# First batch's scores from products of 32 rows, two units at a time in four banks; the second deep layer's weights looked at by ScalarE

## The chip, the cores and the metric

The kernel runs on one core of a Trainium2 chip. The metric is the device time of one launch in microseconds; the median of the runs counts. Each engine (TensorE, VectorE, ScalarE, GpSimd, and SyncE, which issues most transfers) runs its own list of instructions in order, and waits on semaphores that others raise.

## The reference

```python
B, S, E = x.shape                                   # 8, 512, 256; 16 heads of 16
q, k, v = heads(layernorm(x) @ qkv_w.T)
q = q * cos + rotate_half(q) * sin                  # k likewise
scores = einsum('bhqd,bhkd->bhqk', q, k) * scale
# a key counts where j <= i and (i // 64 == j // 64, or i < 4 or j < 4, or |i - j| <= 128)
x = x + (softmax(where(mask, scores, min)) @ v) @ out_w.T
h = layernorm(x)
h = silu(h @ w1.T * s1) * (h @ w2.T * s2)           # 256 -> 1024, weights in (-1, 0, 1)
h = gelu(h @ h1.T * t1);  h = gelu(h @ h2.T * t2)   # 1024 -> 1024, exact gelu
x = x + (h @ w3.T) * s3                             # 1024 -> 256
```

All inputs are float32.

## The kernel before

Eight batches of 512 rows go through in rounds. In round r the feed-forward part of batch r runs (`gated`, then the two deep layers and the down layer) and, in the same steps, the attention of batch r+1 and the normalization, projections and rotation of batch r+2 (`beside_attention`). Round -1 is the opening: attention of batch 0 and preparation of batch 1, with nothing of a feed-forward part beside them. It lasts from about 24 to 117 us. In it TensorE also has to be told whether all feed-forward weights fit a short number format, so that two products with a split operand replace a full float32 product; for that the low halves of the weight words are looked at.

Attention goes by units: a tile of 128 queries (four of them, i) and four heads (four groups, g), so 16 units, n = 4 i + g, and one step of the loop per unit, with four further steps at the end. In step n:
- TensorE: scores of unit n, transposes of the exponentials of unit n-2 (`turn_cur` for the tile's own keys, `turn_prev` for the keys before), at even n the weighted values of units n-4 and n-3, then pieces of other batches: layer-norm transposes (steps 4, 5), q and k projections of batch 1 (steps 6 to 9), output projections of batch 0 (`out_projection`, steps 7, 11, 15), and global scores.
- VectorE: rotation of a projection (`rotary`, steps 7 to 10), masked minima of unit n from the score banks (`masked_min`, four instructions with their reads), the copy of unit n-2's transposes (`keep_cur`), and sums, statistics and splits.
- ScalarE: exponentials of unit n (four instructions), the copy `keep_prev` of unit n-2, copies for batch 1, and looks (`check_weights`).
- GpSimd: the masked queries of unit n+2 (`mask_queries`), casts of staged weights, the second half of each rotation, small copies, reciprocal roots.

The order on each engine is the order of this code; nothing is scheduled otherwise. Only batch 0 takes its scores from masked queries: a product with 128 rows contracts over eight heads at once, and the queries of the other seven are zeroed, so each of the four heads of a unit has its own masked copy of the queries, 128 x 512 elements a unit. The scores of a unit lie in banks 2 and 3, two heads in each. `s_free` counts the halves of units that VectorE has read; the scores of unit n wait until unit n-1 is read. `s_done` counts written halves. Later batches take other stacks (`Qs`, `Ks`) and are not touched.

The looks: ScalarE sums the low halves of 2048 words a look (`check_weights`, seven times). The eight slots of the second deep layer are first combined into slot 0 by VectorE, one slot a step (`look_at_late`, seven times, steps 5 to 11), and then summed by ScalarE in a last, shorter look (step 12). TensorE adds the result in step 15 (`low_found`), and reads it as a branch after step 15. SP loads the second deep layer into the staging area after four looks and four casts (`h2_staged`), and waits for all looks before it copies the residual (`copy_x1`).

## Time and profile before

| | us |
|---|---|
| median of 3 runs | 1118.82 (1117.05 to 1120.84) |
| profiled execution | 1120.17 |
| its span, first to last instruction | 1118.40 |
| TensorE busy, whole span | 1080.8 (97%) |
| VectorE, ScalarE, GpSimd busy | 636.9, 715.0, 485.5 |
| mean granted TensorE clock | 0.994 of 2.4 GHz |

The profile draws the end of a product by a model, and neighbours overlap, so a busy TensorE can still have slack; how long a run of products takes is better read from start to start. A float32 product shows as two records, each with a weight load. Idle time counts only where something on the path stood behind it.

### The profile page before, as it was taken

Reading aid. Unit: us, or ns where it says so; the run is one execution under the profiler, and the core shown is the slowest. Engines: PE = TensorE matmul, PEld = TensorE weight load, DVE = VectorE, ACT = ScalarE, POOL = GpSimd, SP = SyncE. Lnnn points to the kernel's source line nnn. Section 1 sums busy time; section 2 is a strip of 40 time slices with the busy share of each in tenths; the row PEclk is TensorE's granted clock in tenths of the full one; section 3 lists DMA queues with packets and bytes.
Section 4 is the critical chain, followed back from the end, with each engine's and each line's share of the span. In section 5 each row is a group of like instructions: output and inputs, shape, how many; then the busy total and the mean of one; then the engine's idle time right before and its main releaser. Section 6 shows DMA issues by size and latency. Waiting matters only on the chain.

```text
span 1118.4 us, 21662 instructions
## 1 busy us (share of the span) xinstructions
PE 1080.8 (97%) x7602; PEld 891.0 (80%) x7602; DVE 636.9 (57%) x1986; ACT 715.0 (64%) x1770; POOL 485.5 (43%) x668
## 2 busy tenths in 40 slices
PE   6888999999999999999999999999999999999998
PEld 3656877889788887879778897788978888878887
DVE  5786656546665557555675456654666544555312
ACT  4645758656668458585586675875676845966422
POOL 5674526325543336254272353622553432532433
PEclk9899999999999999999999999999999999999999
DMA  7956659565473655653565555736556365432540
GB/s 304 324 177 191 196 165 296 176 189 162 152 232 92 193 170 171 187 146 121 187 208 157 149 169 158 239 96 192 167 156 200 103 182 170 123 104 71 175 132 21
DMA packets 112797, 190.16 MB, mean 170 GB/s; under 512 B 7216, under 2 KB 66864, under 8 KB 111664
## 3 DMA queue, kind: packets, MB, share of 16 engines
q1 hardware_dynamic: 112256, 182.45, 52.5%
q10 hardware_dynamic: 432, 6.29, 1.3%
q8 instruction: 64, 1.05, 0.4%
q14 instruction: 45, 0.37, 0.1%
HBM read 150.97 MB, written 45.09 MB: 175 GB/s over the span
## 4 chain that ended last, share of the span: by engine, by line
PE 81%; ACT 9%; DVE 4%; POOL 3%; issue 2%; DMA 0%; POOLq 0%; ACTq 0%; DVEq 0%
PE bank L754 36%; PE bank L724 11%; PE bank L613 5%; PE bank L540 5%; PE bank L778 4%; PE bank L658 4%; PE bank L624 4%; PE bank L632 3%; ACT Sm L909 2%; PE bank L571 2%; PE bank L683 2%; POOL a_lo L1386 2%; ACT L929 2%; ACT a_hi L930 2%; ACT a_act L929 1%
## 5 line engine op out<-in xcount | busy, mean ns | idle before, releaser
L909 ACT ACTIVATE Sm<-Sm,smin 128x260 f32<-128x260 f32 (+2 forms) x512 | 241.4, 473 | 173.4 <-DVE smin L1109 173.1
L754 PE MATMUL bank<-b_hi,W 128*128 128x512 f32 x512 | 214.3, 419 | 0.2 <-POOL b_lo L1386 0.2
L754 PE MATMUL bank<-a_hi,W 128*128 128x512 f32 x512 | 208.2, 407 | 0.1
L754 PE MATMUL bank<-b_lo,W 128*128 128x512 f32 x512 | 201.6, 394 | 0.0
L754 PE MATMUL bank<-a_lo,W 128*128 128x512 f32 x512 | 201.1, 393 | 0.0
L1124 DVE COPY PT<-bank 128x512 f32<-128x512 f32 x128 | 87.9, 686 | 125.6 <-PE bank L658 117.0
L724 PE MATMUL bank<-x_hi,W 128*128 128x256 f32 x512 | 124.9, 286 | 0.0
L724 PE MATMUL bank<-x_lo,W 128*128 128x256 f32 x512 | 123.4, 283 | 0.0
L1395 POOL TENSOR_TENSOR a_lo<-a_act,a_hi 128x256 fp32r<-128x256 f32 x128 | 94.2, 739 | 61.9 <-ACT a_hi L961 61.9
L1386 POOL TENSOR_TENSOR a_lo<-a_act,a_hi 128x512 fp32r<-128x512 f32 x64 | 80.9, 1289 | 82.1 <-ACT a_hi L930 82.1
L1109 DVE CUSTOM_DVE_ANT_0 Sm<-bank,msk,gmin 128x256 f32<-128x256 f32 x256 | 108.2, 479 | 10.1 <-PE bank L613 10.1
L754 PEld LDWEIGHTS bank<-b_hi,W 128*128 128x128 f32 x512 | 96.6, 189 | 18.3 <-issue 2.8
L754 PEld LDWEIGHTS bank<-a_hi,W 128*128 128x128 f32 x512 | 96.4, 188 | 17.6 <-issue 1.4
L754 PEld LDWEIGHTS bank<-a_lo,W 128*128 128x128 f32 x512 | 96.7, 189 | 16.1
L1289 POOL TENSOR_SCALAR ve<-mv 128x1 f32<-128x1 f32 x64 | 16.7, 261 | 209.1 <-DVE mv L1144 202.9
L754 PEld LDWEIGHTS bank<-b_lo,W 128*128 128x128 f32 x512 | 96.9, 189 | 13.2
L724 PEld LDWEIGHTS bank<-x_hi,W 128*128 128x128 f32 x512 | 98.1, 192 | 2.7 <-issue 2.7
L1386 POOL TENSOR_TENSOR b_lo<-b_act,b_hi 128x512 fp32r<-128x512 f32 x64 | 81.2, 1291 | 43.1 <-ACT b_hi L930 42.5
L724 PEld LDWEIGHTS bank<-x_lo,W 128*128 128x128 f32 x512 | 98.3, 192 | 0.0
L909 ACT ACTIVATION_READ_ACCUMULATOR Sm<-Sm,smin 128x1 f32 x512 | 95.9, 187 | 0.0
L1197 DVE SCALAR_TENSOR_TENSOR a_act<-bank,scales,silu 128x256 f32<-128x256 f32 x128 | 61.8, 483 | 58.2 <-ACT silu L967 57.9
L1160 DVE TENSOR_SCALAR a_sum<-bank,scales 128x512 f32<-128x512 f32 x64 | 47.8, 746 | 82.3 <-PE bank L754 82.3
(121 smaller groups left out, 2242.1 us busy)
## 6 DMA issues: line engine op xcount, KB each, us to landing
W<-w_scratch SPq DMA_DIRECT2D x168, 512.0 KB, 4.0
qk_scratch<-split SPq DMA_DIRECT2D x56, 512.0 KB, 3.9
Qs<-qk_scratch SPq DMA_DIRECT2D x112, 128.0 KB, 4.6
Ks<-qk_scratch SPq DMA_DIRECT2D x14, 1024.0 KB, 8.9
w_scratch<-in_ffn_w SPq DMA_DIRECT2D x22, 512.0 KB, 6.9
x_in<-in_x SPq DMA_DIRECT2D x8, 512.0 KB, 7.1
stage_a<-in_ffn_w ACTq DMA_DIRECT2D x2, 2048.0 KB, 11.2
x<-in_x SPq DMA_DIRECT2D x8, 512.0 KB, 3.9
```

What stands on the lines that cost most here:

```text
L540: mm = nc.tensor.matmul(qk_bank(b, n)[:, :], qkv_w[:, kk, col:col + P], xnT[:, kk, :], start=(kk == 0), stop=(kk == NF - 1))
L613: mm = nc.tensor.matmul(bank[2 + half][:, c2 * KEYS + lo:(c2 + 1) * KEYS], lhsT, rhs, start=True, stop=True)
L624: mm = nc.tensor.transpose(bank[5][:, c * P:(c + 1) * P], unit_scores(n, P)[:, c, :], ident)
L724: mm = nc.tensor.matmul(bank[DOWN_BANKS[s % 4]][:, u * HALF:(u + 1) * HALF], lhsT.bitcast(F32) if general else lhsT, rhs, start=(kk == 0 a ...
L754: mm = nc.tensor.matmul(bank[n % 2][:, :], lhsT.bitcast(F32) if general else lhsT, rhs, start=(kk == 0 and part == 0), stop=(kk == NH - 1 ...
L909: ex = nc.scalar.activation(row, row, ACT.Exp, bias=smin[:, r, c:c + 1], scale=-1.0, accum_out=rowsum[:, i % 2, col:col + 1])
L1109: tt = nc.vector.tensor_tensor_reduce(out=unit_scores(n, lo)[:, c, :], in0=bank[2 + half][:, c2 * KEYS + lo:(c2 + 1) * KEYS], in1=msk[:, i ...
L1124: nc.vector.tensor_copy(PT[:, n % 2, 1, :, :].rearrange("p c q -> p (c q)"), bank[5][:, :])\
L1160: nc.vector.tensor_scalar((b_sum, a_sum)[layer][:, m, :], bank[n % 2][:, :], scales[:, 2 + layer, m:m + 1], None, ALU.mult).then_inc(sum_k ...
L1197: nc.vector.scalar_tensor_tensor(a_act[:, m, half * HALF:(half + 1) * HALF], bank[DOWN_BANKS[s % 4]][:, HALF:SEQ], scales[:, 1, m:m + 1], ...
L1386: nc.gpsimd.tensor_tensor(lo[:, m, :], full[:, m, :], hi[:, m, :].bitcast(F32), ALU.subtract)\
L1395: nc.gpsimd.tensor_tensor(a_lo[:, m, cols], a_act[:, m, cols], a_hi[:, m, cols].bitcast(F32), ALU.subtract).then_inc(up_split, 1)
```

## The change

A group of eight products now makes the scores of two units. For head pairs, the rows of the projected queries lie in four strips of 32, two heads in each. Each product takes 32 rows: strip u of the queries, with the even or the odd head of the strip zeroed (`parity`, made once from the head mask), against strip u of the keys. The four strips write to banks 0 to 3, and e = 0, 1 picks the half of the bank. The masked queries shrink to two copies for two units, 128 x 256 elements. In even steps `scores_of_first` makes both units; in odd steps of batch 0 there are no scores. It waits until both units before are read. The look by VectorE is gone; ScalarE looks at all eight slots of the second deep layer itself, two a look, in steps 5, 7, 9 and 11, and its other looks move (`LOOK_STEPS`): eleven full looks instead of seven and a short one.

```diff
-CHECKS = (SLOTS + 6) // 2
+CHECKS = (2 * SLOTS + 6) // 2
...
+LOOK_STEPS = (1, 3, 5, 7, 9, 11, 12)
...
-        q_masks = sb("q_masks", [P, MASKED_RING, UH, P], at=ks_at + 2 * NF * SEQ * 4)
+        q_masks = sb("q_masks", [P, MASKED_RING, 2, P], at=ks_at + 2 * NF * SEQ * 4)
...
                 if a == 0:
-                    pe.wait_ge(q_masked, n + 1)
-                    if g % 2 == 0 and i == 0:
-
-                        pe.wait_ge(rope_done, g + 2)
+                    if g % 2 == 0:
+                        scores_of_first(n)
+                    return
                 if n:
                     pe.wait_ge(s_free, HALVES * a + 2 * n)
-                elif a:
+                else:
 
                     pe.wait_ge(mul_done, GATED * a - 2)
                 lo = 0 if i else P
                 for half in range(2):
                     for c2 in range(2):
                         pair = g * UH // 2 + c2
-                        keys = slice(i * P + lo - P, (i + 1) * P)
-                        if a:
-                            lhsT, rhs = Qs[:, pair, half, :], Ks[:, pair, keys]
-                        else:
-                            lhsT, rhs = q_masks[:, n % MASKED_RING, 2 * c2 + half, :], k_first[:, g // 2, keys]
-                        mm = nc.tensor.matmul(bank[2 + half][:, c2 * KEYS + lo:(c2 + 1) * KEYS], lhsT, rhs,
-                                              start=True, stop=True)
+                        mm = nc.tensor.matmul(bank[2 + half][:, c2 * KEYS + lo:(c2 + 1) * KEYS],
+                                              Qs[:, pair, half, :],
+                                              Ks[:, pair, i * P + lo - P:(i + 1) * P], start=True, stop=True)
                     mm.then_inc(s_done, 1)
+
+            def scores_of_first(n):
+
+                i, f = n // GROUPS, n % GROUPS // 2
+                pe.wait_ge(q_masked, n // 2 + 1)
+                if i == 0:
+
+                    pe.wait_ge(rope_done, 2 * f + 2)
+                wait(pe, s_free, 2 * n)
+                lo = 0 if i else P
+                for e in range(2):
+                    for u in range(4):
+                        rows = slice(32 * u, 32 * (u + 1))
+                        mm = nc.tensor.matmul(bank[u][:, e * KEYS + lo:(e + 1) * KEYS],
+                                              q_masks[rows, n // 2 % MASKED_RING, e, :],
+                                              k_first[rows, f, i * P + lo - P:(i + 1) * P], start=True, stop=True)
+                        if e:
+                            mm.then_inc(s_done, 1)
...
                     values_of_first(-2)
                 if n == KNOWN - 1:
                     pe.wait_ge(low_found, 1)
+                    pe.wait_ge(s_free, 2 * (KNOWN - 1))
                     nc.tensor.matmul(bank[0][0:1, 0:1], low_all[:, :], minus_half, start=True, stop=True)\
                         .then_inc(low_added, 1)
                 step(-1, n, False)
...
-                if n < CHECKS:
-                    if n % 2 == 0 and n < 4:
-                        act.wait_ge(h1_staged[n // 2], 16)
-                    elif n == 4:
-                        act.wait_ge(up_staged, 16)
-                    elif n == 6:
-                        act.wait_ge(dn_staged, 16)
-                    words = stage_a[:, 2 * n:2 * n + 2, :] if n < SLOTS // 2 else stage_b[:, 2 * n - SLOTS:2 * n - SLOTS + 2, :]
-                    words = words.rearrange("p s c -> p (s c)").bitcast(U16)
-                    halves = words[:, 0:4 * SLOT:2]
+                if n < 4:
+                    act.wait_ge(h1_staged[n // 2], 16)
+                    words = stage_a[:, 2 * n:2 * n + 2, :]
+                elif n < 6:
+                    act.wait_ge(up_staged, 16)
+                    words = stage_b[:, 2 * n - 8:2 * n - 6, :]
+                elif n < 10:
+                    act.wait_ge(h2_staged[n - 6], 16)
+                    words = stage_a[:, 2 * n - 12:2 * n - 10, :]
                 else:
-                    act.wait_ge(late_seen, SLOTS - 1)
-                    halves = stage_a[:, 0, :].bitcast(U16)[:, 0:2 * SLOT:2]
+                    act.wait_ge(dn_staged, 16)
+                    words = stage_b[:, 4:6, :]
                 wait(act, low_summed, n)
-                nc.scalar.activation(halves if n == CHECKS else junk[:, :], halves, ACT.Copy,
-                                     accum_out=low_sum[:, n:n + 1]).then_inc(low_summed, 1)
+                nc.scalar.activation(junk[:, :], words.rearrange("p s c -> p (s c)").bitcast(U16)[:, 0:4 * SLOT:2],
+                                     ACT.Copy, accum_out=low_sum[:, n:n + 1]).then_inc(low_summed, 1)
...
-                    if r == -1 and n in (2, 4):
-                        check_weights(SLOTS // 2 + n // 2 - 1)
+                    if r == -1 and n in LOOK_STEPS:
+                        check_weights(4 + LOOK_STEPS.index(n))
                     if r == -1 and n == 0:
                         check_weights(3)
-                    if r == -1 and n == 9:
-                        check_weights(CHECKS - 1)
-                    if r == -1 and n == 12:
-                        check_weights(CHECKS)
...
                 for half in range(2):
                     dve.wait_ge(s_done, HALVES * a + 2 * n + half + 1)
                     for c2 in range(2):
-                        c = 2 * c2 + half
+                        c = 2 * c2 + half if a else 2 * half + c2
+                        ps = bank[2 + half if a else g % 2 * 2 + half]
                         h = g * UH + c
                         tt = nc.vector.tensor_tensor_reduce(
-                            out=unit_scores(n, lo)[:, c, :], in0=bank[2 + half][:, c2 * KEYS + lo:(c2 + 1) * KEYS],
+                            out=unit_scores(n, lo)[:, c, :], in0=ps[:, c2 * KEYS + lo:(c2 + 1) * KEYS],
                             in1=msk[:, int(i == 1), lo:KEYS], scale=1.0,
                             scalar=gmin[:, i - 2, h:h + 1] if i > 1 else FAR_OFF,
                             op0=ALU.add, op1=ALU.min, accum_out=smin[:, r, c:c + 1])
...
-            def look_at_late(j):
-
-                if j == 1:
-                    dve.wait_ge(h2_staged[0], 16)
-                else:
-                    dve.wait_ge(late_seen, j - 1)
-                    if j % 2 == 0:
-                        dve.wait_ge(h2_staged[j // 2], 16)
-                first = stage_a[:, 0, :].bitcast(I32)
-                nc.vector.tensor_tensor(first, first, stage_a[:, j, :].bitcast(I32), ALU.bitwise_or).then_inc(late_seen, 1)
...
-                dve.wait_ge(low_summed, CHECKS + 1)
+                dve.wait_ge(low_summed, CHECKS)
...
-                    if r == -1 and 1 <= n - 4 < SLOTS:
-                        look_at_late(n - 4)
...
+            nc.vector.tensor_reduce(parity[:, :], headmask.rearrange("p (s e) -> p e s", e=2), AX.X, ALU.add)\
+                .then_inc(parity_made, 1)
...
-                i, g = n // GROUPS, n % GROUPS
-                pool.wait_ge(rope_done, 2 * (g // 2) + 1)
+                i, f = n // NF, n % NF
+                pool.wait_ge(rope_done, 2 * f + 1)
+                if n == 0:
+                    pool.wait_ge(parity_made, 1)
                 if n >= MASKED_RING:
-                    pool.wait_ge(s_done, 2 * (n - MASKED_RING) + 2)
+                    pool.wait_ge(s_done, 4 * (n - MASKED_RING + 1))
                 nc.gpsimd.tensor_tensor(
-                    q_masks[:, n % MASKED_RING, :, :], q_first[:, g // 2, i * P:(i + 1) * P].unsqueeze(1).broadcast_to([P, UH, P]),
-                    headmask[:, g % 2 * UH:(g % 2 + 1) * UH].unsqueeze(2).broadcast_to([P, UH, P]), ALU.mult)\
-                    .then_inc(q_masked, 1)
+                    q_masks[:, n % MASKED_RING, :, :],
+                    q_first[:, f, i * P:(i + 1) * P].unsqueeze(1).broadcast_to([P, 2, P]),
+                    parity[:, :].unsqueeze(2).broadcast_to([P, 2, P]), ALU.mult).then_inc(q_masked, 1)
...
-                    if r == -1 and n + 2 < UNITS:
-                        mask_queries(n + 2)
+                    if r == -1 and n % 2 == 0 and n // 2 + 2 < UNITS // 2:
+                        mask_queries(n // 2 + 2)
...
             rotary(0, 1)
             mask_queries(0)
             rotary(0, 2)
+            rotary(0, 3)
             mask_queries(1)
-            rotary(0, 3)
```

On TensorE, from the first output projection to the scores of unit 10, before (L683 output projection, L613 scores, L624 and L632 the two transposes, L658 weighted values, L540 projections):

```order
L683 MATMUL bank<-out_w,featT 128x256 x2
L613 MATMUL bank<-k_first,q_masks 128x256 x4
L624 MATMUL bank<-consts,Sm 128x128 x4
L632 MATMUL bank<-consts,Sm 128x128 x4
L658 MATMUL bank<-PT,v_even 32x128 x8
L658 MATMUL bank<-PT,v_odd 32x128 x8
L540 MATMUL bank<-xnT,qkv_w 128x512 x2
L613 MATMUL bank<-k_first,q_masks 128x256 x4
L624 MATMUL bank<-consts,Sm 128x128 x4
L632 MATMUL bank<-consts,Sm 128x128 x4
L540 MATMUL bank<-xnT,qkv_w 128x512 x2
L613 MATMUL bank<-k_first,q_masks 128x256 x4
```

The scores of units 8, 9 and 10 stand apart there, four products each. After (the lines in the same roles are L699, L627, L640, L648, L674, L543):

```order
L699 MATMUL bank<-out_w,featT 128x256 x2
L627 MATMUL bank<-k_first,q_masks 128x256 x8
L640 MATMUL bank<-consts,Sm 128x128 x4
L648 MATMUL bank<-consts,Sm 128x128 x4
L674 MATMUL bank<-PT,v_even 32x128 x8
L674 MATMUL bank<-PT,v_odd 32x128 x8
L543 MATMUL bank<-xnT,qkv_w 128x512 x2
L640 MATMUL bank<-consts,Sm 128x128 x4
L648 MATMUL bank<-consts,Sm 128x128 x4
L543 MATMUL bank<-xnT,qkv_w 128x512 x2
L627 MATMUL bank<-k_first,q_masks 128x256 x8
```

The scores of unit 9 have moved up to those of unit 8, eight products in one place, and the second eight (units 10 and 11) stand where unit 10's stood.

On ScalarE, from the copy behind unit 9's exponentials on, before (L909 exponentials, L916 the copy `keep_prev`, L953 looks, L882 splits):

```order
L916 COPY PT<-bank 128x512
L953 ACTIVATE junk,low_sum<-stage_b 128x2048
L882 ACTIVATE split<-q 128x512
L909 ACTIVATE Sm,rowsum<-Sm,smin 128x260 x4
L916 COPY PT<-bank 128x512
L882 ACTIVATE split<-k 128x512
L909 ACTIVATE Sm,rowsum<-Sm,smin 128x260 x4
L916 COPY PT<-bank 128x512
L909 ACTIVATE Sm,rowsum<-Sm,smin 128x260 x4
L916 COPY PT<-bank 128x512
L953 ACTIVATE stage_a,low_sum<-stage_a 128x1024
```

Two looks stand there, one behind unit 9 and the short one behind unit 12. After (L926, L933, L969, L899):

```order
L933 COPY PT<-bank 128x512
L969 ACTIVATE junk,low_sum<-stage_a 128x2048
L899 ACTIVATE split<-q 128x512
L926 ACTIVATE Sm,rowsum<-Sm,smin 128x260 x4
L933 COPY PT<-bank 128x512
L899 ACTIVATE split<-k 128x512
L926 ACTIVATE Sm,rowsum<-Sm,smin 128x260 x4
L933 COPY PT<-bank 128x512
L969 ACTIVATE junk,low_sum<-stage_a 128x2048
L926 ACTIVATE Sm,rowsum<-Sm,smin 128x260 x4
L933 COPY PT<-bank 128x512
L969 ACTIVATE junk,low_sum<-stage_b 128x2048
```

The short look at slot 0 behind unit 12 has become a full look at the down layer, and a look at the second deep layer stands behind unit 11, where none stood.

## Rows read from the trace of the kernel before

**Rows 1.** Stretches: length; busy (count) of PE, PEld, DVE, ACT, POOL; clock; DMA; GB/s.
```profile
24.00:40.00 16.00, 12.66 (x78) 10.13 (x80) 8.76 (x48) 12.38 (x40) 12.64 (x16) 0.79 0.67 243
40.00:62.00 22.00, 16.20 (x97) 11.62 (x86) 18.67 (x54) 12.61 (x39) 16.25 (x19) 0.89 1.00 319
62.00:86.00 24.00, 21.55 (x153) 15.96 (x153) 20.43 (x57) 12.51 (x37) 17.08 (x19) 0.96 0.36 135
86.00:103.00 17.00, 14.79 (x142) 11.94 (x140) 12.90 (x47) 12.06 (x42) 7.65 (x14) 1.00 0.40 125
103.00:117.00 14.00, 12.10 (x118) 8.89 (x119) 6.02 (x17) 4.62 (x17) 2.18 (x7) 1.00 1.02 315
117.00:1118.00 1001.00, 988.31 (x6992) 824.27 (x6992) 557.76 (x1739) 653.03 (x1584) 417.47 (x575) 1.00 0.52 161
```

**Rows 2.** Instructions by line and shape, 24 to 103 us: busy, mean | idle before.
```profile
L613 PE MATMUL bank<-k_first,q_masks 128*128 128x256 f32 x96 | 25.1, 408 | 1.2 <-DVE smin L1109 1.2
...
L1320 POOL TENSOR_TENSOR q_masks<-q_first,consts 128x512 f32<-128x512 f32 x15 | 19.0, 1270 | 0.0
L909 ACT ACTIVATE Sm<-Sm,smin 128x260 f32<-128x260 f32 x32 | 15.9, 499 | 10.4 <-DVE smin L1109 10.4
L1109 DVE CUSTOM_DVE_ANT_0 Sm<-bank,msk,gmin 128x256 f32<-128x256 f32 x32 | 13.5, 478 | 5.3 <-PE bank L613 5.3
...
L1181 DVE TENSOR_TENSOR stage_a<-stage_a 128x1024 int32<-128x1024 int32 x7 | 8.5, 1218 | 0.0
...
L613 PE MATMUL bank<-k_first,q_masks 128*128 128x128 f32 x32 | 5.8, 338 | 0.8 <-DVE smin L1109 0.8
...
L916 ACT COPY PT<-bank 128x512 f32<-128x512 f32 x9 | 5.1, 563 | 0.0
...
L953 ACT ACTIVATE junk<-stage_a 128x2048 uint16<-128x2048 uint16 x2 | 3.8, 1912 | 0.0
```

**Rows 3.** VectorE in order of time: start, length [idle before, whom it waited for].
```profile
26.64 0.29 DVE L1109 CUSTOM_DVE_ANT_0 Sm<-bank,msk 128x128 f32<-128x128 f32 x1 [0.87 <-PE bank L613]
...
35.98 0.29 DVE L1109 CUSTOM_DVE_ANT_0 Sm<-bank,msk 128x128 f32<-128x128 f32 x1 [2.76 <-PE bank L613]
...
46.80 0.42 DVE L1109 CUSTOM_DVE_ANT_0 Sm<-bank,msk 128x256 f32<-128x256 f32 x1 [1.23 <-PE bank L613]
...
64.54 0.48 DVE L1109 CUSTOM_DVE_ANT_0 Sm<-bank,msk,gmin 128x256 f32<-128x256 f32 x1 [3.83 <-PE bank L613]
...
86.95 0.47 DVE L1109 CUSTOM_DVE_ANT_0 Sm<-bank,msk,gmin 128x256 f32<-128x256 f32 x1
```

**Rows 4.** TensorE in order of time, same columns.
```profile
32.72 1.97 PE L581 MATMUL bank<-qkv_w,xnG 128*64 128x256 f32 x4 [0.98 <-DVE Gs_next L1075]
...
48.70 1.97 PE L613 MATMUL bank<-k_first,q_masks 128*128 128x256 f32 x8
...
52.32 1.88 PE L540 MATMUL bank<-xnT,qkv_w 128*128 128x512 f32 x4
...
60.76 2.08 PE L683 MATMUL bank<-out_w,featT 128*128 128x256 f32 x4 [2.24 <-DVE rot L1052]
```

**Rows 5.** Chain of waits, 0 to 130 us: start, length, what.
```profile
87.90 1.01 PE bank L658 x32
...
90.83 0.44 PE bank L624 x4
...
103.78 0.66 PE bank L632 x4
```

**Rows 6.** ScalarE in order of time.
```profile
84.65 0.50 ACT L909 ACTIVATE Sm<-Sm,smin 128x260 f32<-128x260 f32 x1
...
91.14 1.37 ACT L953 ACTIVATE stage_a<-stage_a 128x1024 uint16<-128x1024 uint16 x1
```

**Rows 7.** Stretches: length, TensorE busy (count), granted clock, DMA share, GB/s.
```profile
60.00:62.00 2.00, 1.24 (x3) 0.66 1.04 310
...
64.00:66.00 2.00, 2.00 (x14) 0.99 0.00 0
```

More of the change, by code:

```diff
@@ L199, in layer_kernel @@
         rstd2 = sb("rstd2", [P, NT])
-        low_sum = sb("low_sum", [P, CHECKS + 1])
+        low_sum = sb("low_sum", [P, CHECKS])
         low_all = sb("low_all", [P, 1])
+        parity = sb("parity", [P, 2])
         exact_int = sb("exact_int", [1, 1], I32)
@@ L260, in layer_kernel @@
         q_masked = sem("q_masked")
+        parity_made = sem("parity_made")
         q_stacked = [sem(f"q_stacked{f}") for f in range(NF)]
```

3 lines of the change are left out of this document (1 added, 2 removed).

## The prediction

> **What bounds the kernel now.** I began with the busy time by stretches [rows 1]. From 117 us on TensorE is busy for 988 of 1001 us at full clock, and the change touches nothing there; that part can only move as a whole. So everything is decided between 24 and 117 us, the opening stage, in which batch 0's attention runs without deep layers beside it. No engine is full there. TensorE is busy for 12.66 of 16, 16.20 of 22, 21.55 of 24 and 14.79 of 17 us, VectorE for 18.67 of 22 and 20.43 of 24 in the middle, GpSimd for 16.25 of 22 and 17.08 of 24; ScalarE is the loosest, 12.61 of 22 and 12.51 of 24. The stage is a loop through all of them: scores (TensorE), masked minima (VectorE), exponentials (ScalarE), transposes (TensorE), copies (VectorE). What a removed instruction is worth is read from who was waiting at its place.
>
> The grouped lines give the amounts [rows 2]: score products 25.1 + 5.8 us on TensorE, query masks 19.0 us on GpSimd, seven looks of 1.218 us on VectorE, ScalarE's looks of 1.912 us each, and exponentials of 0.499 us, so 2.0 us for a unit of four heads. VectorE's order of time shows where it starved for scores: 0.87 us before unit 1, 2.76 before unit 3, 1.23 before unit 5, 3.83 before unit 8 [rows 3].
>
> **The score products.** Removed: 64 products with 128 rows. Added: 64 with 32 rows, in eight groups of eight (two units), four at a time on different rows of the array and in four banks. The trace holds no product of 32 rows. If the four run side by side, a group of full width costs two products' time: one product with 256 columns is two records, 0.408 us each as drawn [rows 2], but the eight records of a unit end in 1.97 us [rows 4], so 0.49 a product; a lower end of about 1.0 us a group. If they run one after the other it is 3.9 us. The nearest row is the product with 32 columns, four of which also use separate strips: 16 of them (32 records) end in 1.01 us [rows 5], while 128-column records take 0.44 us for four, which makes 3.5 us for 32 [rows 5]. So strips do run side by side, 3.5 times as fast, switches in and out included. Against that, each 32-row product still loads 128 columns of weights; if the load sets the pace, the same 0.11 us a record gives 1.8 us for 16 records. I take 1.3 us, with 1.0 and 3.9 as ends.
> The Trainium skill (TensorEngine Tiling (Array Packing), Tiling Modes) speaks against such small groups: a change of tiling mode drains the engine. The 1.01 us above includes two changes, so by that row the price is at most 0.2 us a group and alters nothing below.
>
> The second half of the edit is when scores come. A unit's scores used to wait for the minima of the unit before, with one or two other jobs ahead of them in TensorE's queue; now the odd unit finds its scores ready, and the even one waits for eight products instead of four. The queue of TensorE behind the new wait holds the transposes of an earlier unit, as before.
>
> Stretch A, 24 to 46.8 us (units 0 to 5). Unit 1's wait of 0.87 and unit 3's of 2.76 go [rows 3]; the latter came from the 1.97 us of values for the global keys ahead of unit 3's scores [rows 4]. What is late next is the copy of unit 1's transposes, which stand behind the same 1.97 us: it can come about 3.9 us earlier, with 0.3 us from waits between half units included. Unit 5's 1.23 goes too, and unit 4 pays some 0.3 for the larger group. A is -4.9 us (taking 3.9 + 1.23 - 0.3, rounded).
>
> Stretch B, 46.8 to 64.5 us (units 5 to 8). Here ScalarE gets a look between unit 5's exponentials and the copy of the second normalized half, after which comes the first q projection, at 52.32 [rows 4]. Unit 5's minima began at 46.80 and take four times 0.478 less some overlap, 1.7 us [rows 2, 3]; 4.9 earlier they end at 43.6. ScalarE would start that copy at 43.6 + 2.0 + 2.0 = 47.6 and end it some 0.6 later (a copy is 0.563 [rows 2]), so the projection starts at 48.2: 4.1 us before, though 4.9 were won. The pieces that the new looks read are loaded by SP behind four looks and four placements of GpSimd, neither of them later than now, so I take no wait for data; a late piece would add to B. Then one look of 1.2 us leaves VectorE ahead of the k rotation, which the 2.08 us output projection waits for [rows 4]; -5.3. Unit 8's scores stay behind that projection, at low clock; eight products instead of four cost 0.3. B ends at -5.0, measured at unit 8's minima, 64.54 [rows 3].
>
> Stretch C, 64.5 to 86.95 us, where unit 12's minima begin [rows 3]. VectorE is full here, 20.43 of 24 us [rows 1], and loses four looks, 4 x 1.22 = 4.9 us. Given back: between nothing and a projection of 1.88 [rows 4], since the third projection waits for a residual sum of VectorE, and a look used to fill that gap; statistics and a split of VectorE stand there too, so I take 0.55. C is -4.3, sum -9.3. GpSimd loses eight of sixteen masks, and the others halve (128x256 instead of 128x512). That is some 14 of its 19.0 us; I cost it at nothing beyond VectorE's gain, as GpSimd must still make 2 rotations' sums a unit here. What hides this is VectorE's own queue; if GpSimd is the true bound of C, up to 3 us more are won.
>
> Stretch D, 86.95 us to the transposes at 103.78 [rows 5] (units 12 to 15). VectorE could gain 1.5 more, but ScalarE now has looks after units 11 and 12, 2.0 + 2.0 in place of the shorter one of 1.37 at 91.14 [rows 6]. Following its queue, in which unit 11's exponentials began at 84.65 [rows 6] and should by then be some 8.1 earlier (5.0 and three looks of 1.2, less 0.55): unit 11 from 76.6 to 78.5, copy 79.0, look 80.9, unit 12 to 82.9, copy 83.4, look 85.4, unit 13 to 87.3, copies to 88.1, then the global part of the values on TensorE and the head copies on VectorE, unit 15's minima at 90.1 to 91.8, its exponentials to 93.7, its copy 94.2. The transposes start at 94.3 instead of 103.78: sum -9.5. So ScalarE's looks, net 4 x 2.0 - 1.4 = 6.6 us (with the read of each sum), lie mostly beside other work, and eat the last gain.
>
> The tail to the first gated products at 117 us is the same chain. A single small reduction for the mask of parities is added on VectorE before it has work at 15 us: nothing. SP waits for all looks only before the residual copy, which comes after the stage: nothing. The key load that waits for the last scores comes earlier with them.
>
> **The clock.** When it waited 2.24 us for VectorE's rotation, up to 60.76, the granted clock fell, to 0.66 in the mean of the next two microseconds [rows 4, 7], that is a mix of the 1.2 and the 2.4 GHz level; it stood at 0.79 in the mean from 24 to 40 us and 0.89 from 40 to 62 [rows 1]. With about 20 us less work in the stage TensorE idles more, and where it was at 1.00, from 86 to 117 us, I expect about 0.9. The chain of the tail holds some 10 of its 12.10 busy us [rows 1], so 10 x (1/0.9 - 1) = +1.1. Ends: 0, and +10 if the whole tail runs at half. Total -9.5 + 1.1 = -8.4 us.
>
> **The rivals.**
> 1. The products do not run side by side: 3.9 us a group, the edit does not do what it says. Each of six full groups then delays its even unit by up to 2.5 us, of which VectorE's copies and rotations cover about 1.5; +1.0 x 6, so -2.5 to -3.5 and about 1115.5. The 1.01 us for 16 strip products speaks against, the full weight loads for it.
> 2. ScalarE becomes the bound from unit 5 on: the 6.6 us of looks lie on the path almost whole, +4: about 1114.5. For it: 2.0 + 0.5 + 2.0 = 4.5 us on odd steps, where VectorE's pace from unit 8 to unit 12, (86.95 - 64.54) / 4 = 5.6 us a unit [rows 3], becomes 4.4 without a look. Against: it idled half of the middle [rows 1].
> 3. More is won: GpSimd was C's bound and the clock holds; -8.4 - 3 - 1.1 - 1 from A, about 1105.
> 4. Slower: the clock stays low in the stage. The busy times of rows 1 from 24 to 117 us sum to 77.3; without 30.9 of scores and with 9 for eight groups, 55 us of work remain on TensorE. At half clock for a share f of it the work takes 55 x (1 + f). It passes the stage's 93 us at f = 0.69, and at 0.8 it is 99, +6: about 1125. Between full and that point TensorE is merely busier, and a busier engine had its clock back from 64 us on [rows 7], which speaks against.
> The Trainium skill (TensorE: Matmul & The Clock Gate, HAM oscillation) says that an engine which pauses between groups falls to the low clock again and again; the fall after the wait of 2.24 us agrees with it, the full clock of 86 to 103 us with its pauses does not.
>
> **How the numbers follow.** The profiled run took 1120.17 us, its span 1118.40 and 1.77 around it; the sum makes 1120.17 - 8.4 = 1111.8. The median of the runs, 1118.82, lies 1.35 below that run, so I forecast 1118.82 - 8.4 = 1110.4. About 0.3%, 3.4 us, is what a measurement of this kernel can tell from no change: faster means below 1115.5, slower above 1122.2. Chances: this forecast (1106.5 to 1113.5) 0.52, rival 1 0.13, rival 2 0.13, rival 3 0.13, rival 4 with all that lies between it and no change 0.09. Faster takes the forecast, rival 3, and most of rivals 1 and 2: 0.86. Within 0.3% falls what rivals 1 and 2 leave together with the mild half of rival 4: 0.09. Slower is the rest of rival 4: 0.05. The range runs from 1103.5, below rival 3, to 1116.0, above rivals 1 and 2; it leaves out rival 4 and the far ends of 1 and 3, some 0.17.
>
> **What would show it.** In the profile after: a group of eight products with 256 columns near 1.3 us (3.9 would be rival 1); VectorE without its waits before units 1, 3 and 5; unit 8's minima from about 59.5; unit 12's minima near 77.7; unit 11 and 12 looks right behind exponentials, with VectorE waiting for transposes behind them; the first gated products near 108.5 instead of 116.9; from there on the same length. The forecast fails if the clock falls in the tail for long, if ScalarE is behind VectorE by more than a unit from unit 6 on, or if eight products cost more than 1.8 us.

## The result, and the profile after

Over 14 executions each, the changed kernel took 1115.86 us in the median (1110.52 to 1117.97), the kernel before 1119.10 beside it. The ratio is 0.9955, interval 0.9944 to 0.9967: about 5.0 us less, where 8.4 were forecast. The profiled execution was one of the two shortest, 1110.53 us with a span of 1108.7, and its mean granted clock 0.994 was that of the profile before. The two at 1110.5 us had 0.991 and 0.994, the other twelve 0.985 to 0.989 and 1114.1 to 1118.0 us. The 14 executions of the kernel before spread over 5.3 us, those of the changed kernel over 7.5. This spread is the theme of what follows.

Stretches of the profile after, columns as in [rows 1]:

```profile
24.00:40.00 16.00, 10.12 (x92) 6.44 (x90) 11.48 (x58) 15.64 (x48) 12.30 (x20) 0.79 0.80 297
40.00:62.00 22.00, 18.08 (x134) 11.46 (x134) 14.56 (x52) 15.61 (x46) 8.03 (x13) 0.84 0.89 282
62.00:86.00 24.00, 16.64 (x180) 11.31 (x178) 20.80 (x71) 20.02 (x55) 14.27 (x26) 1.00 0.60 211
86.00:103.00 17.00, 12.95 (x159) 9.81 (x158) 8.69 (x28) 7.51 (x25) 2.28 (x7) 1.00 1.04 322
...
117.00:1108.00 991.00, 978.51 (x6907) 813.35 (x6905) 552.53 (x1727) 645.22 (x1565) 412.44 (x567) 1.00 0.52 161
```

ScalarE, the loosest engine of [rows 1], is now busy for 20.02 us of the 24 from 62 to 86 us, nearly as full as VectorE with its 20.80. In this execution the clock is at 1.00 from 62 us on. The instructions of 24 to 103 us by line and shape, as in [rows 2]:

```profile
L926 ACT ACTIVATE Sm<-Sm,smin 128x260 f32<-128x260 f32 x32 | 15.9, 501 | 4.2 <-DVE smin L1122 4.2
L1122 DVE CUSTOM_DVE_ANT_0 Sm<-bank,msk,gmin 128x256 f32<-128x256 f32 x32 | 13.5, 477 | 3.7 <-PE bank L627 3.7
...
L969 ACT ACTIVATE junk<-stage_a 128x2048 uint16<-128x2048 uint16 x6 | 11.5, 1909 | 0.0
...
L627 PE MATMUL bank<-k_first,q_masks 32*128 32x256 f32 x96 | 8.8, 490 | 0.2 <-DVE smin L1122 0.2
...
L1324 POOL TENSOR_TENSOR q_masks<-q_first,parity 128x256 f32<-128x256 f32 x7 | 4.3, 613 | 0.0
```

The products with 256 columns went from 25.1 to 8.8 us, the masks from 19.0 to 4.3; ScalarE's wait for minima fell from 10.4 to 4.2 us. TensorE in order of time, as in [rows 4]:

```profile
30.92 1.97 PE L584 MATMUL bank<-qkv_w,xnG 128*64 128x256 f32 x4 [1.22 <-DVE Gs_next L1087]
33.87 2.09 PE L627 MATMUL bank<-k_first,q_masks 32*128 32x256 f32 x16
...
55.05 1.13 PE L699 MATMUL bank<-out_w,featT 128*128 128x256 f32 x4 [2.01 <-DVE rot L1064]
56.11 1.15 PE L627 MATMUL bank<-k_first,q_masks 32*128 32x256 f32 x16
...
81.25 0.66 PE L648 MATMUL bank<-consts,Sm 128*128 128x128 f32 x4 [1.53 <-ACT PT L933]
...
83.33 1.15 PE L627 MATMUL bank<-k_first,q_masks 32*128 32x256 f32 x16
```

A group of eight products ends in 1.15 us at full clock and in 2.09 at half; L584, the values for the global keys, still stands at half clock with its 1.97 us. The output projection ahead of unit 8's scores, 2.08 us in [rows 4], takes 1.13, because the clock was back by then. VectorE, as in [rows 3], at the first minima of units 0, 5, 6, 8 and 12:

```profile
25.04 0.29 DVE L1122 CUSTOM_DVE_ANT_0 Sm<-bank,msk 128x128 f32<-128x128 f32 x1 [1.33 <-PE bank L627]
...
41.07 0.41 DVE L1122 CUSTOM_DVE_ANT_0 Sm<-bank,msk 128x256 f32<-128x256 f32 x1
...
45.19 0.43 DVE L1122 CUSTOM_DVE_ANT_0 Sm<-bank,msk 128x256 f32<-128x256 f32 x1 [1.90 <-PE bank L627]
...
57.41 0.48 DVE L1122 CUSTOM_DVE_ANT_0 Sm<-bank,msk,gmin 128x256 f32<-128x256 f32 x1 [2.42 <-PE bank L627]
...
75.64 0.48 DVE L1122 CUSTOM_DVE_ANT_0 Sm<-bank,msk,gmin 128x256 f32<-128x256 f32 x1
```

Units 1, 3 and 5 no longer wait for scores; unit 8 still does, 2.42 us instead of 3.83. Unit 6, which did not wait before, now waits 1.90 us: a group makes the scores of units 6 and 7, and starts only when unit 5 is read. The chain of waits, as in [rows 5]:

```profile
67.27 0.47 ACT PT L933
67.74 1.53 ACT junk L969
...
76.37 0.47 ACT PT L933
76.84 1.36 ACT junk L969
...
81.20 0.48 ACT junk L969
...
93.46 0.65 PE bank L648 x4
```

The looks L969 behind units 9, 11 and 12 now stand in the chain. In the chain before, a look of VectorE stood ahead of unit 8, and from 68.60 to 84 us it went through GpSimd, for instance through this rotation:

```profile
58.32 1.13 DVE stage_a L1181
...
80.52 2.21 POOL rot L1308
```

ScalarE in order of time, as in [rows 6]:

```profile
53.17 0.51 ACT L926 ACTIVATE Sm<-Sm,smin 128x256 f32<-128x256 f32 x1 [3.72 <-DVE smin L1122]
...
64.66 0.63 ACT L899 ACTIVATE split<-k 128x512 fp32r<-128x512 f32 x1 [2.94 <-POOL k L1314]
...
76.74 1.91 ACT L969 ACTIVATE junk<-stage_a 128x2048 uint16<-128x2048 uint16 x1
```

It still idles, 3.72 and 2.94 us at a time, but not where the looks stand.

### The profile page after: what moved, and what is told of

The parts are those of the page before. It is cut to its first block, busy times and chain, and to the rows that moved or that the text cites. A ratio compares the mean times of both kernels' runs of the same rounds, so it can differ in the third digit from the quotient of the medians.

```text
span 1108.7 us, 21643 instructions
## 1 busy us (share of the span) xinstructions
PE 1065.2 (96%) x7602; PEld 872.9 (79%) x7602; DVE 627.1 (57%) x1980; ACT 721.5 (65%) x1776; POOL 467.3 (42%) x660
## 4 chain that ended last, share of the span: by engine, by line
PE 80%; ACT 10%; DVE 4%; issue 2%; POOL 2%; DMA 0%; POOLq 0%; ACTq 0%; DVEq 0%
PE bank L770 36%; PE bank L740 11%; PE bank L543 5%; PE bank L794 5%; PE bank L674 4%; PE bank L610 4%; PE bank L640 4%; ACT Sm L926 3%; PE bank L648 3%; PE bank L574 2%; PE bank L699 2%; DVE Sm L1122 2%; POOL a_lo L1390 2%; ACT L946 2%; ACT a_hi L947 2%
## 5 line engine op out<-in xcount | busy, mean ns | idle before, releaser
L926 ACT ACTIVATE Sm<-Sm,smin 128x260 f32<-128x260 f32 (+2 forms) x512 | 241.6, 474 | 160.7 <-DVE smin L1122 160.3
L926 ACT ACTIVATION_READ_ACCUMULATOR Sm<-Sm,smin 128x1 f32 x512 | 96.5, 188 | 0.0
```

The source lines that it names most:

```text
L926: ex = nc.scalar.activation(row, row, ACT.Exp, bias=smin[:, r, c:c + 1], scale=-1.0, accum_out=rowsum[:, i % 2, col:col + 1])
```

## The experiments

Two theories. The work theory: what was won in stretches A to C (units 0 to 5, 5 to 8 and 8 to 12) was given back by ScalarE's looks, which lie on the path. The clock theory: the work shrank as summed, and TensorE, now idle more often, loses its full clock for longer in most executions than in the profiled one. The table has every kernel that ran: the starts of the first minima of units 5, 8 and 12 and of the first gated product in its profile (one execution each), its median, its ratio to the kernel before on the same chip, and the clocks of its executions.

| | unit 5 | unit 8 | unit 12 | gated | median us | ratio (interval) | clock |
|---|---|---|---|---|---|---|---|
| before | 46.80 | 64.54 | 86.95 | 116.82 | | | 0.993–0.995 |
| after | 41.07 | 57.41 | 75.64 | 106.50 | 1115.86 | 0.9955 (0.9944–0.9967) | 0.985–0.994 |
| after_again | 41.03 | 57.53 | 76.61 | 110.55 | 1113.55 | 0.9940 (0.9919–0.9961) | 0.986–0.993 |
| only_scores | 40.84 | 60.47 | 83.69 | 112.70 | 1116.08 | 0.9971 (0.9955–0.9987) | 0.985–0.989 |
| only_looks | 46.61 | 62.78 | 81.28 | 112.81 | 1116.74 | 0.9967 (0.9954–0.9981) | 0.995–0.996 |
| no_h2_looks | 40.99 | 57.36 | 76.06 | 108.05 | 1111.09 | 0.9913 (0.9889–0.9936) | 0.988–0.993 |
| wide_pairs | 43.30 | 61.69 | 83.06 | 116.92 | 1122.08 | 1.0017 (1.0003–1.0030) | 0.989–0.995 |
| gaps | 40.71 | 56.94 | 75.06 | 107.62 | 1112.01 | 0.9927 (0.9914–0.9939) | 0.991–0.994 |
| warm | 39.79 | 55.61 | 73.83 | 104.69 | 1108.90 | 0.9890 (0.9874–0.9905) | 1.000 |
| warm_gaps | 39.49 | 53.91 | 72.03 | 102.20 | 1106.77 | 0.9873 (0.9857–0.9889) | 1.000 |
| warm_early | 39.42 | 55.23 | 74.69 | 107.44 | 1112.92 | 0.9936 (0.9915–0.9958) | 0.994–0.997 |
| warm_late | 43.23 | 59.61 | 78.90 | 109.75 | 1112.30 | 0.9930 (0.9907–0.9952) | 0.991–0.994 |
| warm_no_h2 | 40.02 | 54.44 | 72.14 | 101.73 | 1106.25 | 0.9875 (0.9853–0.9897) | 0.999–1.000 |
| before_warm | 43.03 | 58.94 | 81.35 | 111.21 | 1115.26 | 0.9957 (0.9943–0.9970) | 0.999–1.000 |

**The changed kernel once more** (no edit).

> The changed kernel once more, for the spread of its executions. Theory 1 (the clock): the profiled execution at 1110.5 us had a mean granted clock of 0.994, most others 0.985 to 0.988; they lost 4 to 7 us because TensorE stood longer at its low level in the opening stage. An execution near 1115 us should then show about 18 us more at 0.50 between 24 and 107 us, and the same length behind that stage. Theory 2 (something else, transfers that land late): the opening stage keeps its 82 us and the time is lost later, or in waits for transfers. Median 1115, from 1110 to 1118.

The ratio was 0.9940, and its profile, 1112.6 us long at a mean clock of 0.988, was one of the common kind. TensorE in it, in order of time:

```profile
82.22 0.66 PE L648 MATMUL bank<-consts,Sm 128*128 128x128 f32 x4 [1.52 <-ACT PT L933]
84.81 2.09 PE L627 MATMUL bank<-k_first,q_masks 32*128 32x256 f32 x16
...
96.57 0.95 PE L648 MATMUL bank<-consts,Sm 128*128 128x128 f32 x4 [0.20 <-ACT PT L933]
```

Stretches of the same profile: length, TensorE busy (count), granted clock, DMA share, GB/s.

```profile
80.00:82.00 2.00, 0.63 (x4) 1.00 0.90 278
82.00:84.00 2.00, 1.78 (x12) 0.79 0.18 55
84.00:86.00 2.00, 1.61 (x14) 0.50 0.00 0
86.00:88.00 2.00, 2.00 (x18) 0.50 0.00 0
...
98.00:100.00 2.00, 1.64 (x29) 0.50 1.15 347
...
86.00:103.00 17.00, 14.26 (x131) 0.78 0.89 269
103.00:117.00 14.00, 13.02 (x113) 1.00 0.31 113
```

In the profile of the first measurement the same stretch reads:

```profile
80.00:82.00 2.00, 0.75 (x8) 1.00 0.67 208
82.00:84.00 2.00, 1.61 (x20) 1.00 0.03 7
84.00:86.00 2.00, 1.46 (x20) 1.00 0.06 22
86.00:88.00 2.00, 2.00 (x40) 1.00 0.88 232
```

Program and wait are the same (1.53 us for ScalarE's copy there, 1.52 here), but here the clock falls behind it, to the 1.2 GHz level until 88 us and again at 98, and unit 14's scores take 2.09 us instead of 1.15. Counting a mean between the two levels as a mix of them, TensorE stood at the low level for some 27 us from 24 to 112 us, against 14 in the first profile; these are 13.6 us more, where 18 were expected. From unit 12's minima to the first gated product it is 110.55 - 76.61 = 33.94 us here and 106.50 - 75.64 = 30.86 there, and 0.97 us were lost before unit 12. Of the 3.1 us, 2.1 lie ahead of unit 14's transposes, which start at 96.57 here and at 93.46 there, and 0.9 behind them. From the first gated product on the length is the same, 1002.1 us here and 1002.2 there. So two executions of one program lie 4 us apart ahead of it, and TensorE's clock is what differs between them in these rows. That it is the cause is left to the filler products below.

**One part alone.** First the changed kernel with the looks of the kernel before:

```diff
-CHECKS = (2 * SLOTS + 6) // 2
+CHECKS = (SLOTS + 6) // 2
...
+                    if r == -1 and 1 <= n - 4 < SLOTS:
+                        look_at_late(n - 4)
```

Then the kernel before with the changed looks:

```diff
+LOOK_STEPS = (1, 3, 5, 7, 9, 11, 12)
...
-                    if r == -1 and 1 <= n - 4 < SLOTS:
-                        look_at_late(n - 4)
```

> Only the score products and masks are changed; VectorE keeps its seven looks and ScalarE its old ones. By my sum: stretch A -4.9 and B about 0, C 0 (VectorE still full with four looks), D -1.5, clock +1 to +5: 1113 to 1117, about 1115. If ScalarE's new looks are what costs (rival 2 of the prediction), this one is as fast as the whole change or faster; if VectorE's queue bounds the middle, it is 2 to 4 us slower than the whole change at the same clock.

> Only the looks are moved from VectorE to ScalarE; the scores stay as in the kernel before. By my sum: C -4.3, B about +0.5, A 0, D +1: -3, so about 1116, with the granted clock as in the kernel before, since TensorE keeps its work. If the clock is what eats the gain of the whole change, this run's executions scatter little (within 3 us).

The medians were 1116.08 and 1116.74 us. By the ratios the scores alone bring 3.2 us and the looks alone 3.7, and both together 5.0 to 6.7. Stretch C, from unit 8 to unit 12, is 22.41 us before, 18.23 after, 81.28 - 62.78 = 18.50 with the looks alone and 23.22 with the scores alone: its gain comes with VectorE's looks. The looks alone still have all sixteen wide masks of GpSimd and win nearly as much; the shorter masks and products together brought 0.3 us more there. Stretch A is the scores: unit 5 at 40.84 with the scores alone, at 46.61 with the looks alone. And the clock goes with the scores: 0.985 to 0.989 in every execution with the scores alone, 0.995 to 0.996 with the looks alone. But at that steady clock the executions with the looks alone spread over 5.2 us, and not within 3 as expected, so the spread of a kernel is not the clock's alone.

GpSimd is not out of the matter, though. In the profile before it works with hardly a pause from 68.60 us to the end of the k rotation at 84.08, and its instructions are longer beside a look:

```profile
76.15 1.28 POOL L1308 TENSOR_TENSOR rot<-rot,cos_sin 128x512 f32<-128x512 f32 x1
...
80.39 1.21 DVE L1181 TENSOR_TENSOR stage_a<-stage_a 128x1024 int32<-128x1024 int32 x1
80.48 2.25 POOL L1308 TENSOR_TENSOR rot<-rot,cos_sin 128x512 f32<-128x512 f32 x1
```

The same rotation takes 1.28 us without a look beside it and 2.25 with one. The 15.5 us of GpSimd's sequence are 12.7 with the looks alone (66.84 to 79.54). VectorE's queue had hardly a pause there either, so these runs do not separate what the looks cost as VectorE's time from what they cost as GpSimd's.

**Without the four looks at the second deep layer.**

```diff
-LOOK_STEPS = (1, 3, 5, 7, 9, 11, 12)
+LOOK_STEPS = (1, 3, 12)
...
-                elif n < 10:
-                    act.wait_ge(h2_staged[n - 6], 16)
-                    words = stage_a[:, 2 * n - 12:2 * n - 10, :]
```

> The changed kernel without the four looks at the second deep layer: part of the test on the weights is left out. By my sum these looks cost 2 to 3 us on the path (unit 11's in D, unit 5's in B): 1112 to 1113 median against 1115 of the changed kernel. If they lie beside other work altogether, no difference; if ScalarE is the bound (rival 2 of the prediction), 5 us or more.

It took 1111.09 us, below the 1112 to 1113 expected, and some 3 us less than the changed kernel beside it by the ratios (0.9940 - 0.9913), though the intervals overlap. Its executions had clocks of 0.988 to 0.993, so the price of the looks was still mixed with that of the clock, and the question was put again below with the clock held.

**Wide products, two units at a time.** The order of the change, with the old products of 128 rows and the old masks. A group now waits for the masks of both its units.

```diff
-                pe.wait_ge(q_masked, n // 2 + 1)
+                pe.wait_ge(q_masked, n + 2)
...
-                for e in range(2):
-                    for u in range(4):
-                        rows = slice(32 * u, 32 * (u + 1))
+                for u in range(4):
+                    for e in range(2):
                         mm = nc.tensor.matmul(bank[u][:, e * KEYS + lo:(e + 1) * KEYS],
-                                              q_masks[rows, n // 2 % MASKED_RING, e, :],
-                                              k_first[rows, f, i * P + lo - P:(i + 1) * P], start=True, stop=True)
+                                              q_masks[:, (n + u // 2) % MASKED_RING, 2 * (u % 2) + e, :],
+                                              k_first[:, f, i * P + lo - P:(i + 1) * P], start=True, stop=True)
```

> The changed kernel with products of 128 rows and the sixteen masks of the kernel before, but two units at a time in four banks, and all looks by ScalarE. A group takes 3.9 us instead of 1.15. If the gain comes from the order (scores of two units at once) and from VectorE's queue, it keeps most of the gain, and the busier TensorE keeps its clock at 0.994: 1112 to 1115. If the short products are what counts, even units wait 2.5 us longer in each of six pairs: 1116 to 1120. By the prediction's rival 1 it should be near 1115.5.

1122.08 us: all that the change won is gone, and the time lies above every range expected of it. TensorE in order of time:

```profile
44.91 5.65 PE L626 MATMUL bank<-k_first,q_masks 128*128 128x256 f32 x16 [0.35 <-DVE smin L1120]
...
72.32 3.72 PE L626 MATMUL bank<-k_first,q_masks 128*128 128x256 f32 x16 [0.17 <-POOL q_masks L1320]
```

At 44.91 they stand partly at half clock. At full clock the 16 records take 3.72 us with 128 rows, and 1.15 with 32: 3.2 times as long. So the strips do run side by side. Against the kernel with the looks alone, which has the same products, masks and looks in the old order, the pairing costs 21.37 - 18.50 = 2.9 us from unit 8 to unit 12, and the full-width groups wait for masks for 0.17 us only. So it is the speed of the strips, not the pairing of units, that pays for the order. Unit 5 does come at 43.30, ahead of the 46.80 of the kernel before, but at a clock of 1.00 from 24 to 40 us, where that had 0.79; at full clock it gets there at 43.03 (below).

**Filler products, to hold the clock.** Products of the identity with itself, into a bank that nobody reads then, where TensorE idled. They add work and waits for a free bank, and take nothing away.

```diff
+FILLS = {1: 6, 11: 8, 13: 6}
...
+            def fill(ps, count):
+                for _ in range(count):
+                    nc.tensor.matmul(ps[:, 0:P], ident, ident, start=True, stop=True)
...
+                if r == -1 and half == 0:
+                    fill(MISC, 8)
...
+                if r == -1 and n in FILLS:
+                    pe.wait_ge(s_free, 2 * n)
+                    fill(bank[1], FILLS[n])
...
+                    if r == -1 and n == 7:
+                        pe.wait_ge(s_free, 2 * n)
+                        fill(bank[1], 8)
...
+                    if r == -1 and n == UNITS - 1:
+                        fill(bank[1], 8)
...
+                    if r == -1 and n == 2:
+                        pe.wait_ge(rot_done, 2 * NF)
+                        fill(bank[7], 5)
```

> The changed kernel with products that serve nothing (identity by identity, 0.21 us each) where TensorE stood idle in its profile: 6 behind unit 1's scores, 5 in step 2, 8 before the first layer-norm transposes, 8 before the first output projection, 8, 6 and 8 in steps 11, 13 and 15. They write banks that are free there. Theory 1 (the clock eats the gain): the low stretches go or shrink, the mean clock comes to 0.993 or more in most executions, and the time falls to 1109 to 1112, although work is added. Rival: the low clock is only seen beside the lost time and does not cause it, or the added products lie on the path; then 1115 to 1119.

1108.90 us. By the ratios that is 5.6 to 7.3 us less than the changed kernel took, and it was won by adding work. Its stretches:

```profile
24.00:40.00 16.00, 12.83 (x136) 10.12 (x134) 12.74 (x61) 15.63 (x49) 12.72 (x20) 1.00 0.82 295
40.00:62.00 22.00, 18.01 (x153) 11.75 (x152) 14.89 (x55) 15.39 (x45) 9.39 (x14) 1.00 0.98 307
62.00:86.00 24.00, 20.35 (x235) 14.89 (x234) 20.18 (x71) 21.48 (x61) 13.06 (x24) 1.00 0.63 207
86.00:103.00 17.00, 14.68 (x144) 11.64 (x144) 8.11 (x26) 6.77 (x24) 1.71 (x6) 1.00 0.92 298
```

The clock is 1.00 throughout, and its four executions lie within 2.4 us of each other. From unit 12 to the gated product it takes 30.86 us, as in the profile of the first measurement, which had its full clock there without fillers.

**Only the late fillers, only the early ones.** `FILLS = {11: 8, 13: 6}` and the eight of the last step; or the others.

> The changed kernel with filler products (identity times identity, into a bank that nobody reads then) only in steps 11, 13 and 15, from about 82 us on. Filling all of the stage gave 1108.9 us, none about 1114. If what the clock costs lies mostly in the stretches before 62 us, which are slow in every execution, this gains little: 1112.5 to 1115. If the late stretches, which are slow in some executions only, cost the most: 1109 to 1111.5.

> The changed kernel with the other filler products only: steps 1, 2 and 7 and ahead of the first layer-norm transposes, all before about 62 us. If the early stretches (30 to 36 and 40 to 46 us at the half clock in every execution) cost the most: 1109 to 1111. If the late ones do: 1112 to 1115. If both count alike, the two half-filled kernels stand between 1111 and 1112.5 each.

1112.30 and 1112.92 us, so neither half does it alone: both intervals lie above that of all fillers, which ends at 0.9905. They overlap with each other and with those of the changed kernel, so what either half brings by itself is not shown. In its profile the early half keeps the clock at 1.00 up to 62 us, but it is 0.81 from 62 to 86 us; the late half has 1.00 from 62 us on and 0.68 and 0.77 in the two stretches before.

**The kernel before with the early fillers.** Its low clock lies at 30 to 36, 44 to 47 and 60 to 64 us, so these few reach all of it.

> The kernel before with filler products in the same early places. Its low clock lies at 30 to 36, 44 to 47 and 60 to 64 us. If the clock's cost is one that the change brought, this gains less than the changed kernel does from its fillers (about 5): 1117 to 1120 against about 1120. If the kernel before pays the same, 1113 to 1116, and the change itself is then worth about 6 to 8 us at either clock.

It gained as well, 4.8 us by the ratio, so it paid for its clock too. Two rows of its TensorE, and its VectorE at unit 3:

```profile
31.85 1.08 PE L588 MATMUL bank<-qkv_w,xnG 128*64 128x256 f32 x4
...
56.76 1.13 PE L690 MATMUL bank<-out_w,featT 128*128 128x256 f32 x4 [0.46 <-DVE rot L1066]
...
33.72 0.29 DVE L1123 CUSTOM_DVE_ANT_0 Sm<-bank,msk 128x128 f32<-128x128 f32 x1 [0.60 <-PE bank L620]
```

The first two were 1.97 and 2.08 us in [rows 4], and unit 3's wait was 2.76 in [rows 3]. With the clock held on both sides, the change is worth 111.21 - 104.69 = 6.5 us at the first gated product (by the ratios 0.9890 / 0.9957 = 0.9933, some 7.5).

**The looks with the clock held.** All fillers, and no looks at the second deep layer.

> The changed kernel with all fillers and without the four looks at the second deep layer; a part of the test on the weights is left out, for the price of the looks alone with the clock held. All fillers with the looks took 1108.9. If the looks lie beside other work (the forecast's stretches B and C), this is 1107.5 to 1109. If ScalarE's queue holds the path there, 1104 to 1107.

1106.25 us. Against the profile with looks it gains 1.4 us from unit 5 to unit 8 (15.82 to 14.42), 0.5 from there to unit 12 (18.22 to 17.70) and 1.3 behind it (30.86 to 29.59), and starts its gated products 3.0 us earlier. So about 3 us of the looks lie on the path by the two profiles; by the medians it is 2.7, and by the ratios 1.7, with intervals that overlap. The median falls in the range that was expected if ScalarE's queue holds the path.

**The looks in idle places.** Moved to where ScalarE waits (above all the 3.72 us at 53 us), without and with the fillers.

```diff
-LOOK_STEPS = (1, 3, 5, 7, 9, 11, 12)
+LOOKS = {1: (4,), 3: (5,), 6: (6, 7), 7: (8,), 8: (9,), 10: (10,)}
```

> The changed kernel with ScalarE's looks at other places: two behind unit 6, one each behind units 7, 8 and 10, where its profile shows ScalarE idle (3.72, 1.01, 2.94 and 0.65 us), none behind units 5, 9, 11 and 12. Theory: the looks behind 5, 9, 11 and 12 lay on the path, so 2 to 4 us are won and it comes near the kernel without the looks (1111). Rival: the looks cost where they stand whatever the place, since ScalarE's queue as a whole is full; no gain.

> Both of these edits. If they are independent, their gains add: 1106 to 1109, below the changed kernel's best executions, and below both kernels.

1112.01 and 1106.77 us. With the fillers the gated products start at 102.20, within 0.5 us of the kernel without the four looks. This version, 0.9873 of the kernel before (0.9857 to 0.9889), is faster than both kernels.

## Why the prediction was right, and where it was wrong

Sign and range held; the size was 8.4 us forecast against 5.0. The median of 1115.86 us lies 0.14 us inside the upper end of the range, outside the 1106.5 to 1113.5 of the forecast itself, and nearest to the times of rivals 1 and 2, whose mechanisms do not hold. So the range held because its ends were taken wide, and in part by luck. By its steps:

- **The group of eight products**: forecast 1.3 us, 1.15 at full clock. The row of products with 32 columns was the right neighbour, and the full weight load did not set the pace. Rival 1 falls. The Trainium skill (TensorE: Matmul & The Clock Gate, Part 3: Packing small matmuls — row/col tiling) has a speedup of 3.07 for four row tiles with 512 columns; the 3.2 here, with 256, is near it.
- **Stretch A**: -4.9 forecast, 41.07 - 46.80 = -5.7 seen. But with the clock held it is 39.79 - 43.03 = -3.2: a part of what was removed was time at half clock. Unit 3's wait of 2.76 us, the largest that the sum removes in A, is 0.60 in the kernel before with fillers (33.72 us), where the values for the global keys ahead of it take 1.08 us instead of 1.97.
- **Stretch B**: 0 forecast, 16.34 us after against 17.74, and 15.82 against 15.91 with the clock held. So the 1.4 us more are clock, 0.95 of them the projection (2.08 to 1.13). At full clock the stretch kept its length, as forecast, and the k rotation is the wait ahead of the projection, as forecast.
- **Stretch C**: -4.3 forecast, -4.2 seen (18.23 against 22.41), and the same with the clock held (18.22 against 22.41). The amount held; the way only in part. The forecast had VectorE's queue alone and GpSimd at nothing, but GpSimd stood in the chain before, longer beside each look. Rival 3 falls all the same: its further 3 us were not won, and masks and products together brought 0.3 beyond the looks.
- **Stretch D and the tail**: the forecast let ScalarE's looks eat the last gain (-0.2). Seen, it is 30.86 us against 29.87 from unit 12 to the gated products, so +1.0, and again the same with the clock held (30.86 against 29.86). All of it lies in D, ahead of unit 14's transposes (17.82 against 16.83); the tail behind them takes 13.04 in both. The looks stand where they were expected, behind units 11 and 12 at 76.74 and 81.09 (forecast 79.0 and 83.4), and unit 14's transposes start at 93.46 (94.3). "Mostly beside other work" was right for the larger part: the four looks, 8.0 us by the forecast, have some 3.0 on the path. Rival 2, with almost the whole on it, falls.
- **The sum without the clock**, -9.5: the two profiles have the same mean clock, 0.994, and differ by 9.7 us in span and 10.3 at the gated products. From there on the length is the same, 1002.2 against 1001.6. But with the clock held it is 6.5 (-3.2, -0.1, -4.2 and +1.0 for the four stretches), 3.0 less than forecast: 1.7 in A and 1.2 in D. The other 3.8 of the 10.3 are clock: against their versions with fillers the profile before is 116.82 - 111.21 = 5.6 us late at the gated products, this one 106.50 - 104.69 = 1.8. The sum took such time along, since its rows are drawn at the clock of their execution. That -9.5 came out in the first profile is therefore luck: it needed an execution that kept its clock, one of two in 14.
- **The clock is the step that failed**, in what it was charged on. The prediction took +1.1 us, from a granted clock of 0.9 from 86 to 117 us and the 10 us of products in the tail alone. In the profile of the common kind the clock from 86 to 117 us was 0.88, and the tail, from unit 14's transposes at 96.57 on, took 13.98 us instead of 13.04: +0.9. But the clock was also low from 82 to 90 us, in stretch D, whose products the term left out, +2.1, and from 56 to 60 us, +1.0 before unit 12. Together that execution reaches the gated products 4.0 us later than the first profile. Over the series the term is 9.5 - 5.0 = 4.5 us by the first ratio and 2.8 by that of after_again, where +1.1 was forecast. Its ends, 0 and +10, held.
- **The two counts together**: against its version with fillers the profile of the common kind is 110.55 - 104.69 = 5.9 us late, about what half clock cost the kernel before, 5.6; and what it wins at the gated products, 6.3, is about the 6.5 of work. So counted at one clock the step that failed is the sum, 3.0 us too large, and the change paid little more for its clock than the kernel before. Both are one mistake: the low clock that the kernel before already paid was taken as work that the change removes, and the low clock that stays was charged on the tail alone. The mechanism was named, its place was not.

Of the rule of the Trainium skill (TensorE: Matmul & The Clock Gate, HAM oscillation) that pauses bring the low clock back again and again, the prediction found rows for and against. The runs agree with it as a tendency: with the narrow products alone the clock is 0.985 to 0.989, with the looks alone 0.995 to 0.996. In the first profile the clock stayed at 1.00 behind pauses of 1.53 and 2.30 us, in the common one it fell behind pauses of 1.52 and 2.18 at the same places.

Rival 4's mechanism was at work, short of its turning point: some 27 of the 88 us from 24 to 112 us stood at the low level, and the median stayed below that of the kernel before.

Three things stay open. Why one execution keeps its clock behind a wait of 1.5 us and another loses it was not settled; no run varied the length of that wait. How the cost of the clock divides between the early and the late low stretches is not known better than that filling either half gains less than filling both. And whether VectorE or GpSimd set the pace from unit 8 to unit 12 was not separated.

## What to carry to other kernels

Where a change takes work off TensorE in a stage in which it already idles, make the sum at one clock first: rows drawn at half clock make a removed step look dearer than it is. Then cost the products that stay on the path at both levels, not only those of the tail. A profile of one execution can be the luckiest: compare its mean clock and its time with those of the series before a term is called confirmed. Filler products in TensorE's waits and looks placed where ScalarE waits won another 7 to 9 us here (0.9940 and 0.9955 to 0.9873 by the ratios). And where two engines work side by side, look whether one's instructions are longer beside the other's before a removed instruction is priced by its own engine alone.

## What was not expected of the hardware

One program was granted mean clocks from 0.985 to 0.994 in different executions, with times from 1118.0 to 1110.5 us, while the kernel before stayed within 0.993 to 0.995, though its times, too, spread over 6.1 us in 22 executions. Products added in idle time made it 5.6 to 7.3 us faster. Four products of 32 rows with 256 columns, each of which loads 128 columns of weights, and four more behind them, end in 1.15 us, with products of 128 rows right before and behind them. An instruction of GpSimd beside a look of VectorE of 1.21 us took 2.25 us instead of 1.28.
